# The reciprocal root of head lengths: from ScalarE's square root and a reciprocal to bit arithmetic and Newton steps on VectorE

## The edit

The root on ScalarE goes, with its piece in ScalarE's list (16 letters `f` are taken out of it; the lists of the other engines stay). VectorE forms 1/sqrt from the maximum: a first value by arithmetic on the bits of the number, then two Newton steps of three operations each, in the piece that held the reciprocal, each operation waiting for the one before it. The intermediate value `f.y` is 32 columns of a PSUM bank. GpSimd's Newton step behind it stays.

```diff
-    f.V, f.G = ev("front_V", LN_V + ["ss", "rc"]), ev("front_G", LN_G + ["mx", "q2", "h2", "h", "rs", "z"])
-    f.A, f.P = ev("front_A", LN_A + ["sq", "kq", "pv", "rt"]), ev("front_P", LN_P + ["qkv"])
+    f.V, f.G = ev("front_V", LN_V + ["ss", "r0", "r1", "r2", "r3", "r4", "r5", "rc"]), ev("front_G", LN_G + ["mx", "q2", "h2", "h", "rs", "z"])
+    f.A, f.P = ev("front_A", LN_A + ["sq", "kq", "pv"]), ev("front_P", LN_P + ["qkv"])
...
+    f.y = psP[:, 472:504]
...
             yield
-            w.wait_ge(*f.A.at("rt", c))
-            e.reciprocal(ss[:, 64:96], ss[:, 0:32]).then_inc(*f.V("rc"))
+            w.wait_ge(*f.G.at("mx", c))
+            e.tensor_scalar(f.y.bitcast(I32), ss[:, 32:64].bitcast(I32), -0.5, 1597463007.0, ALU.mult, ALU.add).then_inc(*f.V("r0"))
+            for k in range(2):
+                w.wait_ge(*f.V.at(f"r{3 * k}", c))
+                e.scalar_tensor_tensor(out=ss[:, 0:32], in0=f.y, scalar=-0.5, in1=ss[:, 32:64], op0=ALU.mult,
+                                       op1=ALU.mult).then_inc(*f.V(f"r{3 * k + 1}"))
+                w.wait_ge(*f.V.at(f"r{3 * k + 1}", c))
+                e.tensor_tensor(ss[:, 0:32], ss[:, 0:32], f.y, ALU.mult).then_inc(*f.V(f"r{3 * k + 2}"))
+                w.wait_ge(*f.V.at(f"r{3 * k + 2}", c))
+                e.scalar_tensor_tensor(out=ss[:, 64:96] if k else f.y, in0=ss[:, 0:32], scalar=1.5, in1=f.y, op0=ALU.add,
+                                       op1=ALU.mult).then_inc(*f.V("rc" if k else "r3"))
...
-            yield
-            w.wait_ge(*f.G.at("mx", c))
-            e.activation(ss[:, 0:32], ss[:, 32:64], ACT.Sqrt).then_inc(*f.A("rt"))
```

More of the change, by code:

```diff
@@ L169 @@
     "ACT":
[L170 to L184, removed]
@@ L185 @@
-        "ccbcbbcbcccbeedeeeeeedeeeddelellddellllccccccccccccccdeedeeeeddeddeeeeeeeeeeeeeeeeeeeee",
+        "fffffffffgfgssffffzzgfgfzffffsgfzgfsffzzgzgffffsfszgoooozfoofozffgfoszaaaaaaagsgspppfppffffpoppgsooopofoospp"
+        "goaaaaaasafsffmgfmppmmopgppffffpfpooofooosmmpmsgomafmmaafpafaafpmmapsgpmgpsooooosofffffommmmgpopfpppaaapagsa"
+        "apmmgmmampfsmpfffbbbmmbbbbppmlsollgoooolsolfffffommlmgmlpppopfpcccccpcpacacscpcccgccamdmafspaammddddadmfffgm"
+        "mmsbgbbbobbffgfffposbompoooolllgmommlfplpmlpagpplapaasgacccccpscaccmccccmccmpmfeeepseeaedeeeemeedemdedmddmfg"
@@ new lines @@
+        "ffbbobmbbppbooobosmooffffmmfmplfpolplppppalgallalsaaamgmmcppmcfcccacccmcmcccsccmmfffeedeeeeeebeesdeeeebddddb"
+        "bpbmgpbobooosooolgfffflflmsolfllmmppmplagpapapccacaccaccgcmcccmpccmcmaeedesepseeedememddeeefdedmmefpffbbmgbb"
+        "obbpffbfspffoooooommgmmsplppollppfpplaallagfaagpamlmmmfcscfafcccmcccmcccccmmcgpeedeeeseeemeedebeeddbddbebbfo"
+        "fbpfffboooopoogmmlmmsllppolpplsppapfalmagaammmlapsfcgmfcffamcccccccccccpcmmdeeeeeeseeebeedeeeddbddbmpbbpgbgo"
+        "booooomosmmmplplplpoplapasllapfaafflaffmcmcmccmsccccgccmcccpgcmmameeedeedeeeeeeeseeddpdbdbfpbbbbpmbofgooomoo"
@@ new lines @@
+        "offfmlmsmlpslppopppalllaagaapafflfsffmmmgmgccccccccccacmmcccmmeedeeeeseepeepeebdeeddfddmbpbbbpofbboooooofffm"
+        "lgllmmospmplplalppplfpffffgcascccccccmcmcscccgcammeadeeaaeefeemdeegeeeeepddsamddmgmmfbobbbbbpoooopboofffpsmm"
+        "mmolplplfpffgffsllplpmagmlmmpaccfacccccscccmcmaacccmppmsgegeeeedeedmadededeedeemaeogpbbbmbbbsoooomobppompppp"
+        "oplplalsmamllalmmalaacmpsccpccccmcccccccmmdeeeeeedeeeeeeeaeddddmpbbbbbobmmmpmbopooooppoplllmpmppllolppalmaam"
+        "aacccaccccmccccmcccmameeddeedddedeeeeeeeeepmbbbbbpbmpmbmppmpppbpblbpbbllbpmmlbllmmlmlmllccccccccclcclccclmml"
@@ L186 @@
+        "eedeedeeeddeeededeeempcmcmcmcbbcmcbbbcbccccbcmccmlmmddllmmdedededeeemmleleeleeemeelcccbccccbccbcbbcbcccbeede"
+        "eeeeedeeeddelellddellllccccccccccccccdeedeeeeddeddeeeeeeeeeeeeeeeeeeeee",
     "POOL":
```

## The program it belongs to

```python
def _l2norm(x):
    n = jnp.sqrt(jnp.sum(x * x, axis=-1, keepdims=True))
    return x / jnp.maximum(n, EPS)          # EPS = 1e-12
...
q = _l2norm(split_heads(h @ Wq.T + bq)); k = _l2norm(split_heads(h @ Wk.T + bk))
v = split_heads(h @ Wv.T + bv)

def step(state, qkv):
    q_t, k_t, v_t = qkv
    v_old = jnp.einsum('bhd,bhde->bhe', k_t, state)
    delta = jnp.clip(v_t - v_old, -CLAMP, CLAMP)
    update = jnp.clip(BETA * k_t[..., :, None] * delta[..., None, :], -CLAMP, CLAMP)
    state = state + update
    ...
    o = jnp.clip(jnp.einsum('bhij,bhj->bhi', state, q_t), -CLAMP, CLAMP)
    return (state, o)
```

## Where the time went without the edit

| | |
|---|---|
| time, median of 3 (lowest, highest) | 1454.69 us (1452.4, 1459.79) |
| the profiled execution: time, span | 1454.27 us, 1452.4 us |
| TensorE (PE) busy | 1278.9 us, 88% |
| VectorE (DVE) busy | 1002.2 us, 69%, 4437 instructions |
| ScalarE (ACT) busy | 823.4 us, 57%, 2193 instructions |
| GpSimd (POOL) busy | 911.1 us, 63% |
| chain that ended last, by engine | PE 49%, POOL 19%, issue 13%, DVE 10%, ACT 6% |
| mean granted TensorE clock | 0.902 |
| 0 to 100 us: PE, DVE, ACT busy | 78.1, 61.3, 33.0 us |
| 600 to 700 us: PE, DVE, ACT busy | 94.8, 76.1, 68.5 us |
| 1200 to 1300 us: PE, DVE, ACT busy | 91.2, 55.4, 60.8 us |
| square root (L1391) | 16 of 0.229 us; ScalarE idle ahead of it for POOL 5.2 us in all, 3 times |

### One profiled run, no edit

How to read it: one execution, slowest core, us unless ns; L and a number is a source line. 1 busy time by engine, 2 the same in 40 slices (tenths; PEclk the granted TensorE clock), 3 DMA queues, 4 the chain that set the end, 5 groups by cost and what they waited for, 6 DMA issues and landing times.

```text
span 1452.4 us, 47171 instructions
## 1 busy us (share of the span) xinstructions
PE 1278.9 (88%) x18561; PEld 836.9 (58%) x18561; DVE 1002.2 (69%) x4437; ACT 823.4 (57%) x2193; POOL 911.1 (63%) x1321
## 2 busy tenths in 40 slices
PE   7877888898989989899889999998999989898996
PEld 3333454555656665666656565655656565666664
DVE  4778677877767767687776887877887754564342
ACT  3232253546556575657565666657574636657764
POOL 5345567676856667585776676676857446655531
PEclk8675577989989999799999999898999979999998
DMA  6000001001000000000000000000001010101000
GB/s 169 2 1 11 27 10 27 25 13 28 9 26 11 16 18 9 24 14 19 15 26 11 12 24 9 27 7 22 15 8 30 9 33 8 29 21 30 4 3 7
DMA packets 27256, 29.34 MB, mean 20 GB/s; under 512 B 12145, under 2 KB 22290, under 8 KB 27026
## 3 DMA queue, kind: packets, MB, share of 16 engines
q0 software_dynamic: 8336, 16.73, 4.3%
q1 hardware_dynamic: 18690, 9.51, 2.4%
HBM read 24.90 MB, written 2.29 MB: 19 GB/s over the span
## 4 chain that ended last, share of the span: by engine, by line
PE 49%; POOL 19%; issue 13%; DVE 10%; ACT 6%; another core or an unknown queue 1%; SPq 1%; DMA 1%; POOLq 0%; DVEq 0%; ACTq 0%
PE ps L708 4%; POOL sb L1873 4%; PE ps L541 4%; PE ps L764 3%; PE ps L596 2%; DVE ps L1041 2%; PE ps L610 2%; PE ps L621 2%; PE ps L640 2%; PE ps L643 2%; PE ps L810 2%; POOL sb L1733 2%; DVE ps L1033 2%; PE ps L831 2%; PE ps L751 1%
## 5 line engine op out<-in xcount | busy, mean ns | idle before, releaser
L1873 POOL DMA_INDIRECT sb<-table,sb x240 | 241.6, 1007 | 81.8 <-issue 50.9
L1041 DVE TENSOR_TENSOR_SCAN ps<-ps,sb 128x47 f32<-128x47 f32 (+3 forms) x1024 | 271.1, 265 | 30.6 <-ACT sb L1445 1.6
L1033 DVE TENSOR_TENSOR ps<-sb,ps 128x24 f32<-128x24 f32 (+3 forms) x1024 | 193.1, 189 | 14.7
L541 PE MATMUL ps<-sb 128*128 128x512 bf16 x585 | 184.8, 428 | 8.7 <-ACT sb L1658 2.9
L1733 POOL TENSOR_TENSOR sb<-sb 128x1 f32<-128x1 f32 x128 | 73.2, 574 | 153.2 <-DVE sb L976 151.2
L610 PEld LDWEIGHTS ps<-sb 32*32 32x32 f32 x2032 | 41.5, 109 | 111.6 <-DVE sb L1013 67.5
L610 PE MATMUL ps<-sb 32*32 32x32 f32 x2032 | 70.4, 211 | 39.4 <-DVE sb L1013 35.9
L621 PEld LDWEIGHTS ps<-sb 32*32 32x32 f32 x2032 | 42.0, 109 | 99.6 <-DVE sb L1049 57.0
L982 DVE TENSOR_TENSOR sb<-ps,sb 128x128 f32<-128x128 f32 x112 | 32.3, 289 | 87.4 <-PE ps L892 29.4
L1369 ACT ACTIVATE sb<-ps 128x128 f32<-128x128 f32 x128 | 35.1, 276 | 100.8 <-PE ps L564 92.2
L541 PEld LDWEIGHTS ps<-sb 128*128 128x128 bf16 x585 | 55.8, 107 | 60.9 <-issue 19.1
(11 more groups left out here) (313 smaller groups left out, 3584.0 us busy)
## 6 DMA issues: line engine op xcount, KB each, us to landing
sb<-table,sb POOLq DMA_INDIRECT x240
sb<-in_cs SPq DMA_DIRECT2D x16, 128.0 KB
table<-sb SPq DMA_DIRECT2D x17, 64.0 KB, 1.5
sb<-dscr SPq DMA_DIRECT2D x64, 2.0 KB
out<-sb SPq DMA_DIRECT2D x16, 64.0 KB
sb<-in_x SPq DMA_DIRECT2D x3, 256.0 KB, 5.0
sb<-in_wex SPq DMA_DIRECT2D x1, 512.0 KB, 4.5
sb<-in_rvx SPq DMA_DIRECT2D x1, 512.0 KB, 4.2
```

Of the source, the lines that this page charges most:

```text
L541: e.matmul(b[:, 0:512], onesb[:, :], onesb[:, :].unsqueeze(1).to_broadcast([128, 4, 128]), start=True, stop=True)
L1033: e.tensor_tensor(at(psP, p + ROW - 3 - 2 * m, [ROW, 3], [2, m], [1, 2]), AC[:, row(n, k), :, HIST - 2 * m:HIST].rearrange("p r (a b) -> p ...
L1041: e.tensor_tensor_scan(at(psD, 16 + k + COMB * skip, [COMB, 3 * ROW - skip]), at(psP, p + skip, [1, 3 * ROW - skip]), Q[:, i % 32, skip:3 ...
L1873: e.indirect_dma_start(GA[:, k, :], None, table[0:128 * i + 128, :] if i else table0, bass.IndirectOffsetOnAxis(u[:, k:k + 1], 0)).then_in ...
```

## On the chip

Change in run time: +0.93%.

The changed kernel took 1474.44 us (median of 10 runs, 1465.38 to 1488.19) against 1460.13 us for the kernel before (10 runs, 1452.4 to 1464.68): a ratio of 1.0093, 95% interval 1.0066 to 1.0119. It is slower by about 13.6 us (0.0093 x 1460.13). The ratio leaves out one run of the changed kernel (1488.19 us), which was in a slower state. The prediction was 1449.5 us.

What follows compares the result with a forecast made beforehand. TensorE was taken to set the pace from about 300 us, the VectorE scan weighing more before. From 4.8 us won (7.7 by counted loads), 2.3 lost and 1 us in each of two tiles it wrote 2.5 to 6 us faster: 1449.5 us, 1439 to 1461.

Steps and rivals of the forecast that it cites:

- VectorE's added time: Seven operations replacing the reciprocal: net about 1.0 us a tile, 16 us in all, a good part absorbed, 2.3 us lost.
- 1 us at each of the first two tiles: Near the start the reciprocal is on the chain; longer arithmetic costs 1 us there, and once more in the second tile.
- From about 300 us on TensorE sets the pace.: TensorE, busy 87 to 95% of each 100 us, sets the pace after 300 us; its unchanged work limits the gain.
- ScalarE's relief: Without 16 square roots and some 28 table loads, ScalarE saves 45 of 823 us, worth 4.8 us by chain share.
- six loads on the chain: Table loads ahead of the root or before ScalarE's return to exponentials, counted as removable from the chain: 7.7 us.
- the named one at 508.81 us: A table load on the chain, behind which ScalarE goes back to exponentials, cited as an example of the removable ones.
- The sum: Gains and losses over the whole kernel put together: 2.5 to 6 us faster, 1449.5 us.
- The other side: VectorE's 1.0 us lump before scan steps mostly paid, ScalarE's gain slack: about 1464 us; slower by over 0.5%, chance 0.20.

Runs made afterwards that it cites:

- the first value alone: The changed kernel with both of VectorE's Newton steps left out, only the one operation on the bits kept: 0.9982 of the kernel before, median 1458.07 us.

## Afterwards

### Why the prediction was wrong

- **VectorE's added time, taken as mostly absorbed: 2.3 us for 16 us of work by VectorE's share of the chain, and 1 us at each of the first two tiles.** This step failed, and it is the main cause of the slower kernel. VectorE's busy time rose by 14.7 us, about as foreseen, and nearly all of it was paid. With one operation a tile and no Newton step on VectorE the kernel took 0.9982 of the time before, with one Newton step 1.0033, with both 1.0093: 16.2 us (10 to 22) for the 96 operations of the two steps, which last 6.1 + 6.0 + 3.1 + 3.0 = 18.2 us. The step took VectorE's 31% idle time for slack. While the scan runs VectorE idles 284 to 292 us without a Newton step, with one, with both, and in the kernel before. That idle time is waits and not room: the two longest, of the scan's mask step and of its add step for TensorE's small matmuls, make 113.7 us of the 291.9 before and 112.4 us of the 288.8 after. Work put between two scan steps moved the steps behind it, and the waits came again.
- **"From about 300 us on TensorE sets the pace."** TensorE is the busiest engine there, and still the arithmetic in the last ten tiles alone cost 0.0056, 8.2 us (known to about 6 us). The trace of the changed kernel shows it directly: the seven operations are on the chain that ended last in 13 of 16 tiles, 16.6 us in all, eight of these tiles after 300 us; the reciprocal that they replaced was on it in three tiles, 0.95 us, none of them after 100 us. Where the reciprocal stood in these eight tiles the chain ran over other engines before, in five of them over TensorE. The busiest engine is not the only one whose time counts.
- **ScalarE's relief, taken as 4.8 us won.** The amount was right: 27 table loads fewer (28 foreseen) and 37.2 us less busy time (40 foreseen). With the root put back on ScalarE beside VectorE's new arithmetic the kernel took 1.0086 of the time before, without it 1.0093: no gain, known to about 6 us. The step took 45 us of freed time times ScalarE's share of the chain, and counted six loads on the chain as removable, 7.7 us. Seven were on it, but two of these, the named one at 508.81 us among them, belong to a line with eleven loads before and eleven after; after the change five loads are on the chain, four of them new on it. A piece on the chain is worth at most the distance to the next chain.
- **The sum.** It does not follow from its terms: 4.8 - 2.3 us and 1 us at each of two tiles leave 0.5 us, and with 7.7 us for the loads 3.4 us; written down were 2.5 to 6 us, and 5.2 us were taken for the forecast of 1449.5 us. With its terms as they stood the forecast would have been nearer, but still on the side of faster.
- **The other side.** The strongest way to a slower kernel was named, with its mechanism (a lump of operations in front of the scan's steps, paid in full, with ScalarE's gain slack), and put at 1464 us from a base of 1454.69 us, 9 us slower. The runs agree with it, at 13.6 us; it had a chance of 0.20. The range ended at 1461 us. The base moved as well, from 1454.69 us (3 runs) to 1460.13 us (10 runs), but 1.0093 of the first base, 1468.2 us, is outside the range too.
- **Latency or occupancy.** GpSimd waited 18.0 us for the reciprocal root after the change, 7.7 us before, which looks like a cause. With GpSimd released after the first operation, and the six others run with nobody waiting for them, the wait fell to 5.5 us and the time was 1.0151 of that before (1.0087 to 1.0216, 4 runs). So the wait is not needed for the loss: that VectorE is held is enough. In the trace of the changed kernel the chain goes from the last operation on to VectorE's own next instruction in ten tiles, and to GpSimd in three, so the later arrival has a share at most. Why that kernel came out above the changed one, if it is more than noise, is open.

### What to carry to other kernels

Before moving work onto an engine, ask if a serial recurrence runs on it; if one does, the engine's idle share is no proof of slack, and added operations are best charged at their full duration (here 16.2 of 18.2 us were paid), however small their share of the span. Time freed on an engine is charged at nothing until a run with that relief alone shows otherwise: the share of the chain is an upper bound and not a price. For operations this small, lower their count first: here the second Newton step was about half of the loss. Even so the kernel with one step, at 1.0033, was no faster than the one before.

### What was not expected of the hardware

- The first 300 us differ from trace to trace with the same instructions. The kernel with the first value alone and the one with the full arithmetic from the seventh tile on are the same program up to there, yet between 128 and 242 us, first value alone and then the other:

```profile
128.00:242.00 114.00, 88.35 (x1307) 50.92 (x1307) 90.19 (x470) 38.16 (x103) 77.66 (x114) 0.77 0.08 22
```

```profile
128.00:242.00 114.00, 90.69 (x1246) 53.74 (x1248) 85.03 (x448) 36.85 (x99) 73.76 (x108) 0.66 0.08 22
```

  At a granted clock of 0.77 VectorE got through 470 instructions, at 0.66 through 448. The scan's step 320 began 276.0 us after its first step in the one and 284.0 us in the other. That is half of the 16.2 us in question, so the distance between two single traces is no measure of it; the ratios of many runs are.
- The seven operations on 128x32 take 183 to 196 ns on average, though the reciprocal of that size took 344 ns. The Trainium skill, "VectorE: DVE Perf Modes", section "The TRN2 errata — SBUF-src ops pay a fixed extra latency per instruction", gives (N + 151)/0.96 ns for a float32 add of N columns; by that a 32-column one is estimated at 191 ns, and the tensor_tensor of the changed kernel took 187 ns. A tensor_tensor with four times the columns, 128x128, took 289 ns (L983 of the changed kernel). So it is the number of such operations that costs, and much less their width.
- The same operation on the bits of 128x32 had a mean of 183 ns with its output in PSUM (the changed kernel) and 264 ns with its output in SBUF (the first value alone). In the latter the median was 174 ns and the longest 736 ns, so a few long ones make the mean. The four long ones (736, 284, 682 and 441 ns) all started while GpSimd ran a tensor_tensor from SBUF to SBUF, and ended 36 to 43 ns after it:

```profile
774.17 1.18 POOL L1937 TENSOR_TENSOR sb<-sb 128x512 f32<-128x512 f32 x1
774.71 0.68 DVE L994 TENSOR_SCALAR sb<-sb 128x32 int32<-128x32 int32 x1
```

  With the output in PSUM the operation took 186 ns beside the same instruction of GpSimd. Not every GpSimd instruction held it up, and no run varied this alone, so the cause is not shown.
